# Causal self attention: row maxima of two heads in row pairs, one mask product for four diagonal blocks, short half last

**Trace summary.** The page is one execution under the profiler, slowest core; times in us unless marked ns, Lnnn a source line. Parts: engine busy times, 40 slices in busy tenths (PEclk is TensorE's granted clock), DMA queues, the critical chain, the costliest instruction groups (busy, mean ns, idle before and its releaser), DMA issues. The chain is left out here.

```text
span 3073.9 us, 38967 instructions
## 1 busy us (share of the span) xinstructions
PE 2586.8 (84%) x15252; PEld 906.6 (29%) x15252; DVE 2293.7 (75%) x3010; ACT 1593.1 (52%) x1749; POOL 73.5 (2%) x115
## 2 busy tenths in 40 slices
PE   5588888888888986889999999999999995199707
PEld 4111111111111112563343333334333332122205
DVE  4899999999999901536798998999899864265283
ACT  3867777777777794224444444444444452133302
POOL 3000000000000000001000000000000000000000
PEclk7579999999999998899999999999999997566858
DMA  7300000000000001103100000000000001200001
GB/s 164 108 1 1 1 1 1 1 1 1 1 1 1 1 1 42 55 1 111 61 1 1 26 23 4 22 26 1 4 22 27 4 4 37 67 1 1 10 0 35
DMA packets 42109, 67.08 MB, mean 22 GB/s; under 512 B 8135, under 2 KB 29618, under 8 KB 40424
## 3 DMA queue, kind: packets, MB, share of 16 engines
q1 hardware_dynamic: 38536, 49.24, 5.2%
q0 software_dynamic: 2816, 14.03, 1.6%
q10 hardware_dynamic: 576, 1.33, 0.2%
HBM read 44.55 MB, written 19.95 MB: 21 GB/s over the span
## 5 line engine op out<-in xcount | busy, mean ns | idle before, releaser
L812 ACT ACTIVATE probs<-bank 128x1024 f32<-128x1024 f32 (+1 forms) x816 | 788.1, 1021 | 232.2 <-PE bank L678 231.3
L778 DVE TENSOR_REDUCE cmax<-bank 128x1 f32<-128x493 f32 (+1 forms) x973 | 844.0, 920 | 63.0 <-PE bank L666 39.1
L1723 ACT ACTIVATE probs<-scores,pen 128x1024 f32<-128x1024 f32 (+1 forms) x408 | 454.6, 1114 | 519.6 <-PE scores L1538 491.8
L1633 DVE TENSOR_REDUCE cmax<-maxps 128x2 f32<-128x986 f32 (+1 forms) x563 | 497.9, 907 | 44.7 <-PE maxps L1518 43.2
L1652 DVE TENSOR_TENSOR sums<-sums,probs 128x1024 f32<-128x1024 f32 (+1 forms) x400 | 485.7, 1214 | 53.5 <-ACT probs L1723 51.0
L666 PE MATMUL bank<-K,Q 50*128 50x493 bf16 x1456 | 385.1, 384 | 87.4 <-DVE cmax L778 76.1
L1553 PE MATMUL scores<-probs,Vs 128*64 128x512 f32 (+1 forms) x1632 | 450.3, 631 | 1.2 <-ACT probs L1723 1.2
L690 PE MATMUL bank<-probs,V 128*9 128x512 f32 (+1 forms) x3264 | 435.1, 605 | 6.6 <-ACT Oraw L791 6.0
L678 PE MATMUL bank<-Q,K 50*128 50x512 bf16 (+1 forms) x1632 | 358.0, 386 | 11.3 <-ACT probs L812 8.2
L666 PEld LDWEIGHTS bank<-K,Q 50*128 50x128 bf16 x1456 | 94.4, 93 | 571.8 <-DVE cmax L778 548.8
L1535 PE MATMUL scores<-qH,kH 64*128 64x512 f32 x816 | 236.4, 541 | 2.7 <-DMA shift<-negmT 2.7
(11 more groups left out here) (273 smaller groups left out, 2163.6 us busy)
## 6 DMA issues: line engine op xcount, KB each, us to landing
v_dram<-probs SPq DMA_DIRECT2D x12, 768.0 KB, 3.9
K<-k_parts_dram SPq DMA_DIRECT2D x36, 200.1 KB
Vs<-v_dram POOLq DMA_DIRECT2D x3, 1664.0 KB, 6.9
Vs<-v_dram POOLq DMA_DIRECT2D x3, 1600.0 KB, 6.5
e_w<-in_L_ffn_w SPq DMA_DIRECT2D x16, 256.0 KB, 5.5
ctx_sb<-in_ctx SPq DMA_DIRECT2D x1, 2400.0 KB
ctx_sb<-in_ctx SPq DMA_DIRECT2D x12, 192.0 KB, 6.8
k_parts_dram<-k_parts SPq DMA_DIRECT2D x6, 384.0 KB, 9.0
```

The costliest lines, as they stand in the source:

```text
L778: nc.vector.tensor_reduce(cmax[:, u % 2, n:n + w], mp[:, bank_of(k):bank_of(k) + w, 0:MW], AX.X, ALU.max).then_inc(maxed, 1)
L812: nc.scalar.activation(probs[0:kn, T0 % 2, 2 * b:2 * b + 2, :], sp2[0:kn, n % 2, :, :], ACT.Exp, scale=scale).then_inc(probs_ready, 1)
L1633: nc.vector.tensor_reduce(cmax[:, u % 2, n:n + w], mp[:, b:b + w, 0:MW], AX.X, ALU.max).then_inc(maxed, 1)
L1723: nc.scalar.activation(probs[0:kn, T0 % PROBS, :, :], sp2[0:kn, T0 % 2, :, :], ACT.Exp, bias=T["pen"][0:kn, 1, t:t + 1], scale=scale).then ...
```

**Starting point.**

| What | us |
|---|---|
| measured time, median of 3 (3069.78 to 3073.29) | 3072.34 |
| the profiled execution, its time | 3076.0 |
| its span | 3073.9 |
| PE, DVE, ACT busy in the whole span | 2586.8, 2293.7, 1593.1 |
| first and last start of the maxima's reductions (L2063) | 2689.2, 2858.2 |
| first and last start of the exponentials (L2072) | 2711.0, 2886.1 |
| PE busy in 2860 to 2889, behind the last maximum (granted clock 0.89) | 24.05 of 29 |
| ACT busy in the same stretch | 20.50 of 29 |

**Reference program.**

```python
scores = jnp.einsum('bhqd,bhkd->bhqk', q, k) / jnp.sqrt(jnp.float32(HD))
causal = jnp.tril(jnp.ones((s, s), dtype=bool))
scores = jnp.where(causal, scores, -jnp.inf)
attn = jax.nn.softmax(scores, axis=-1)
y = jnp.einsum('bhqk,bhkd->bhqd', attn, v)
```

**Patch.** The maxima become jobs of four shapes. "diag" writes, for a pair of heads, one wide mask product into each of two banks and adds the eight diagonal blocks of 128 columns to it; one reduction takes both banks. "edge" holds the 384 unmasked columns of the fourth query block and the 128 of the second, and "full" the 512 earlier keys of two heads, in the same two banks. "mid" and "one" use the third bank. The maxima of a row are kept in up to three pieces and joined by the reduction that negates them. Jobs for two banks and for one alternate, and are spread over the score pairs by a table of costs. The last group of heads does its second half of the queries first and the short first half last.

```diff
@@ -1917,8 +1917,9 @@
     K2, Q2, V2, Oraw = T["K2"], T["Q2"], T["V2"], T["Oraw"]
     scale = float(HD0) ** -0.5
     RING = 4
+    UNITS = [(g, f) for g in range(NG - 1) for f in range(2)] + [(NG - 1, 1), (NG - 1, 0)]
     probs = m.sb("probs2", [P, RING, 2, HALF])
-    cmax = m.sb("cmax2", [P, 2, 16, 2])
+    cmax = m.sb("cmax2", [P, 2, 3, 2, 2, 4])
     negm = m.sb("negm2", [P, 2, 16])
     negmT = m.sb("negmT2", [16, 2, P], BF16)
     zeros = m.sb("zeros2", [P, HALF])
@@ -1938,60 +1939,98 @@
     negmT_ready = m.sem("s_negmT_ready")
     shift_ready = [m.sem(f"s_shift_ready{i}") for i in range(2)]
 
-    def entries(f):
+
+
+    COST = {"diag": 1.3, "edge": 1.3, "full": 1.25, "mid": 0.7, "one": 0.7, "shift": 0.5}
+
+    def jobs_of(v):
+
+        f = UNITS[v][1]
+        wide = [(kind, b, 0, 0) for b in range(2) for kind in ("diag", "edge")]
+        narrow = [("mid", 0, 0, i) for i in range(2)]
+        if f == 1:
+            wide += [("full", b, q, 0) for b in range(2) for q in range(2)]
+            narrow += [("one", b, q, i) for b in range(2) for q in range(2, 4) for i in range(2)]
         out = []
-        for x in range(8):
-            i = 4 * f + x % 4
-            if i < 4:
-                out += [(q, 0, (i + 1) * P, True, 0) for q in (x, x + 8)]
-            else:
-                out += [(q, 0, HALF, False, 0) for q in (x, x + 8)]
-                out += [(q, HALF, (i - 3) * P, True, 1) for q in (x, x + 8)]
-        return out + [None]
-
-    ENT = [(u, e) for u in range(NU0) for e in entries(u % 2)]
-    first = [next(n for n, (v, _) in enumerate(ENT) if v == u) for u in range(NU0)] + [len(ENT)]
-    PAIR = [(u, t, b) for u in range(NU0) for t in range(4 * (u % 2) + 4) for b in range(2)]
+        for n in range(max(len(wide), len(narrow))):
+            out += wide[n:n + 1] + narrow[n:n + 1]
+        return [(v,) + j for j in out] + [(v, "shift", 0, 0, 0)]
+
+    JOBS = [j for v in range(NU0) for j in jobs_of(v)]
+    two_banks = [j[1] in ("diag", "edge", "full") for j in JOBS]
+    before = [max((n for n in range(k) if two_banks[n] == two_banks[k]), default=None) for k in range(len(JOBS))]
+    shift_job = {j[0]: k for k, j in enumerate(JOBS) if j[1] == "shift"}
+    PAIR = [(v, t, b) for v in range(NU0) for t in range(4 * UNITS[v][1] + 4) for b in range(2)]
+    start_of = [next(n for n, (w, _, _) in enumerate(PAIR) if w == v) for v in range(NU0)]
+    spent = [sum(COST[j[1]] for j in JOBS[:k + 1]) for k in range(len(JOBS))]
+    lead = shift_job[0] + 9
+    rate = (spent[-1] - spent[lead - 1]) / (start_of[NU0 - 1] - 6)
+    until = []
+    for k in range(len(PAIR)):
+        n = sum(1 for c in spent if c <= spent[lead - 1] + (k + 1) * rate)
+        for v in range(1, NU0):
+            if k + 7 >= start_of[v]:
+                n = max(n, shift_job[v] + 1)
+        until.append(max(n, lead))
 
     with nc.Block() as block:
         @block.sync
         def _(sp):
             sp.dma_start(tri[:], A["tri16"].rearrange("s p q -> p s q")).then_inc(loaded, 16)
-            for u in range(NU0):
-                sp.wait_ge(negmT_ready, u + 1)
-                g, f = u // 2, u % 2
+            for v, (g, f) in enumerate(UNITS):
+                sp.wait_ge(negmT_ready, v + 1)
                 for i, base in enumerate(BASE):
                     for b in range(2):
                         sp.dma_start(Q2[base:base + 1, 2 * g + b, f * HALF:(f + 1) * HALF],
-                                     negmT[8 * i + 4 * b:8 * i + 4 * b + 4, u % 2, :]).then_inc(shift_ready[u % 2], 16)
+                                     negmT[8 * i + 4 * b:8 * i + 4 * b + 4, v % 2, :]).then_inc(shift_ready[v % 2], 16)
 
         @block.tensor
         def _(pe):
-            def entry(n):
-                u, e = ENT[n]
-                bank = n % 3
-                if n >= 3:
-                    pe.wait_ge(maxed, n - 2)
-                if e is None:
-                    pe.wait_ge(negm_ready, u + 1)
-                    nc.tensor.transpose(mp[0:16, bank, 0:P], negm[:, u % 2, :], T["ident"][:]).then_inc(mscored, 1)
+            def product(out, v, b, i, q, k0, w, start):
+                g, f = UNITS[v]
+                r = slice(BASE[i], BASE[i] + ROWS)
+                q0 = f * HALF + q * P
+                return nc.tensor.matmul(out, Q2[r, 2 * g + b, q0:q0 + P], K2[r, 2 * g + b, k0:k0 + w], start=start, stop=True,
+                                        skip_group_check=not start)
+
+            def job(k):
+                v, kind, b, q, h = JOBS[k]
+                off = UNITS[v][1] * HALF
+                if before[k] is not None:
+                    pe.wait_ge(maxed, before[k] + 1)
+                if kind == "shift":
+                    pe.wait_ge(negm_ready, v + 1)
+                    nc.tensor.transpose(mp[0:16, 2, 0:P], negm[:, v % 2, :], T["ident"][:]).then_inc(mscored, 1)
                     return
-                q, k0, w, diag, _ = e
-                pr, q0 = 2 * (u // 2) + q % 8 // 4, u % 2 * HALF + q % 4 * P
-                r = slice(BASE[q // 8], BASE[q // 8] + ROWS)
-                ins = nc.tensor.matmul(mp[:, bank, 0:w], Q2[r, pr, q0:q0 + P], K2[r, pr, k0:k0 + w], start=True, stop=True)
-                if diag:
-                    ins = nc.tensor.matmul(mp[:, bank, w - P:w], T["ident16"][:], tri[:, 0, :], start=False, stop=True,
-                                           skip_group_check=True)
+                if kind == "diag":
+                    for i in range(2):
+                        nc.tensor.matmul(mp[:, i, :], T["ident16"][:], tri[:, 0, :].unsqueeze(1).broadcast_to([P, 4, P]),
+                                         start=True, stop=True)
+                    for x in range(4):
+                        for i in range(2):
+                            ins = product(mp[:, i, x * P:(x + 1) * P], v, b, i, x, off + x * P, P, False)
+                elif kind == "edge":
+                    for i in range(2):
+                        product(mp[:, i, 0:3 * P], v, b, i, 3, off, 3 * P, True)
+                    for i in range(2):
+                        ins = product(mp[:, i, 3 * P:HALF], v, b, i, 1, off, P, True)
+                elif kind == "full":
+                    for i in range(2):
+                        ins = product(mp[:, i, :], v, b, i, q, 0, HALF, True)
+                elif kind == "mid":
+                    for x in range(2):
+                        ins = product(mp[:, 2, 2 * x * P:2 * (x + 1) * P], v, x, h, 2, off, 2 * P, True)
+                else:
+                    ins = product(mp[:, 2, :], v, b, h, q, 0, HALF, True)
                 ins.then_inc(mscored, 1)
 
             def score(n):
-                u, t, b = PAIR[n]
-                f = u % 2
+                v, t, b = PAIR[n]
+                g, f = UNITS[v]
                 c0 = max(0, t - 4 * f) * P
                 if n >= 2:
                     pe.wait_ge(probs_ready, n - 1)
-                pr = u // 2 * 2 + b
+                pr = 2 * g + b
                 for i in range(2):
                     r = slice(BASE[i], BASE[i] + ROWS)
                     ins = nc.tensor.matmul(sp2[:, n % 2, i, c0:HALF], K2[r, pr, t * P:(t + 1) * P],
@@ -2004,14 +2043,14 @@
 
             def weigh(n):
 
-                u, t, _ = PAIR[n]
-                f = u % 2
+                v, t, _ = PAIR[n]
+                g, f = UNITS[v]
                 c0 = max(0, t - 4 * f) * P
-                if t == 0 and u >= 1:
-                    pe.wait_ge(acc_free, u)
+                if t == 0 and v >= 1:
+                    pe.wait_ge(acc_free, v)
                 pe.wait_ge(probs_ready, n + 1)
                 for j in range(GH):
-                    ins = nc.tensor.matmul(acc[32 * j:32 * j + VW, c0:HALF], V2[:, t, 4 * (u // 2) + j, :],
+                    ins = nc.tensor.matmul(acc[32 * j:32 * j + VW, c0:HALF], V2[:, t, 4 * g + j, :],
                                            probs[:, (n - 1 + j // 2) % RING, j % 2, c0:HALF], start=(t == 0), stop=(t == 4 * f + 3),
                                            skip_group_check=True)
                 ins.then_inc(weighed, 2)
@@ -2019,61 +2058,71 @@
             pe.wait_ge(loaded, 16)
             pe.wait_ge(zer, 1)
             nc.tensor.matmul(acc[:], zeros[:, 0:P], zeros[:], start=True, stop=True)
-
-            lead = first[1] + 20
-            for n in range(lead):
-                entry(n)
-            n = lead
-            for k, (u, t, b) in enumerate(PAIR):
+            done = 0
+            while done < lead:
+                job(done)
+                done += 1
+            for k, (v, t, b) in enumerate(PAIR):
                 if (t, b) == (0, 0):
-                    pe.wait_ge(shift_ready[u % 2], 64 * (u // 2 + 1))
+                    pe.wait_ge(shift_ready[v % 2], 64 * (v // 2 + 1))
                 score(k)
-                while n < min(len(ENT), lead + (k + 1) * (len(ENT) - lead) // (len(PAIR) - 26)):
-                    entry(n)
-                    n += 1
```

(62 more changed lines are left out.)

**Effect.** The kernel needs nearly the same time, 0.37% less.

The changed kernel takes 3061.05 us (median of 20 runs, 3055.13 to 3067.62) and the kernel before 3072.69 us (20 runs, 3064.53 to 3084.32). The ratio is 0.9963, 95% interval 0.9953 to 0.9974: faster by 11.6 us, a little over half of the 21 us forecast, and inside the range near its upper end.

The account below looks back on a forecast made before the run. TensorE was taken as the bound: 51 us falling to 30, less up to 5, nets 16 us, about 20 at the granted clock; plus 2 to 3 and 2, less 3 for waits, about 21. Predicted 3051 us, between 3034 and 3063.

Parts of the forecast that it names:

- VectorE's fewer reductions: VectorE's 192 reductions, 99.3 us in a stage of about 200 us, become 112 larger ones; this matters little by itself.
- diagonal work: Product and mask work on TensorE's diagonal jobs, with edge and middle blocks after, falls from 51 us to 30 us.
- single products: On TensorE, 32 whole-width products now stand alone without a side-by-side partner, costing up to 5 us.
- the clock: TensorE's net gain of 16 us at a fast clock becomes about 20 us at the granted 0.69.
- a diagonal job of four blocks for two heads: After the change on TensorE, two wide masks cost 0.53 us and four pairs of 128 at most 0.64.
- whole-width pairs run side by side: On TensorE, two whole-width products of the two row halves take 0.32 us, the same as one alone.
- the masks break the pairs: A whole-array mask behind each diagonal product breaks all pairs; an entry costs 0.48 us at 512 columns, 0.32 at 128.
- waits of TensorE on the two shared banks: Some of TensorE's gain goes to waiting for the two shared banks, taken as 3 us.
- The way to the other side: Without a second buffer, TensorE waits for reductions before many of 48 two-bank jobs: 29 us, kernel 3080 us; slower 0.06.
- the short half last: At the stage's end, maxima spread over more pairs and the stretch without them halves: 2 to 3 us gained.
- The lead-in: The stretch ahead of the stage's first exponential saves about 2 us.

**Why the gain came, and why it was half of the forecast.**

**The main cause.** The kernel became 11.6 us faster because TensorE had 45.7 us less to do in the self attention, of which 29.7 us came back as waiting (both in the profiled executions). The change makes TensorE's work smaller by taking the mask products out from between the score products. A mask product takes all 128 rows of the array and a score product of a head 50 of them, and each change between the two kinds cost 0.10 to 0.11 us at the fast clock. The kernel before had 128 mask products of 128 columns, one behind each product on the diagonal, so about 256 changes in its work on the maxima; the changed one has 32 masks of 512 columns in 16 jobs and about 32 changes. TensorE's time on the maxima fell from 93.95 to 58.47 us. With each diagonal block masked by itself again, and nothing else changed, it was 95.00 us, and the kernel took 3119.07 us instead of 3061.05. With the same instructions, but two products ahead of each two masks and so half the changes, the kernel took 3078.78 us. The first of these is slower than even the kernel before (3072.69 us), for the most part because it keeps the waits that the change brought: TensorE is idle for 46.0 us of its stage, where it was 17.3 us in the kernel before.

By the Trainium skill's page "TensorEngine Tiling (Array Packing)", under "Key Properties", a change of the tiling mode drains TensorE. The traces agree in this: where 128-column products and masks alternate, each next instruction starts 0.16 us after the last and its weight load no earlier, while two masks in a row start 0.07 us apart. That a drain is the mechanism is not shown beyond that.

**What bounds the stage.** The forecast took TensorE as the bound and VectorE's fewer reductions as worth little. For the kernel before that held: TensorE was busy for 92% of the stage and waited for a reduction for 1.5 us in all. In the changed kernel it holds outside of the lead-in and four blocks of jobs, in which VectorE sets the pace. With the joined reductions cut into one per bank, VectorE had 4.0 us more to do and the kernel took 4.6 us more.

**The size of TensorE's saving.** The forecast had 51 us of diagonal work falling to 30 us, less 5 us for single products, which is 16 us at the fast clock, and 20 at the granted one (16 over its 0.69 would be 23). TensorE's busy time in the stage fell by 45.7 us, more than twice that. Of this 10.2 us were in matmuls that the change does not touch, since the granted clock rose from 0.67 to 0.77; the forecast kept it at 0.69. The maxima fell by 35.5 us. If the clock shortened them as it did the other matmuls, about 10 us of that are the clock's too, and 25 us are left for the new form of the jobs, near the forecast. So the term that was mis-sized is above all the clock. A second slip is smaller: a diagonal job of four blocks for two heads was priced at 1.17 us and took 0.85, as its eight products took 0.32 us and not 0.64.

**The reason given for it.** The forecast said that whole-width pairs run side by side and that the masks break the pairs. Both are so, but the pairs are the smaller part. An estimate from the traces: side by side, a pair of 128-column products saves 0.05 us, and a change of kind costs twice that; there were 64 such pairs on the diagonal to win, or some 3 us, and some 224 changes to save, or 22 to 25 us. The forecast's prices, read from whole steps of the trace, held both without parting them. Nor do the pairs have to be adjacent: with all products of one row half issued ahead of those of the other, they still ran side by side (0.34 us for the eight), and the kernel took 3061.29 us.

**The step that failed: the waits.** The forecast took 3 us for waits of TensorE on the two shared banks. Its idle time in the stage grew by 29.7 us, from 17.3 to 47.1. The way to the other side that the forecast named was TensorE standing before the next two-bank job until VectorE had read the last, 29 us in all. In size it came true, but it was not spread over the 48 two-bank jobs. TensorE was idle for 23.6 us in four blocks, in which 11 or 12 jobs stand between two score pairs, and for 9.7 us in the lead-in (4.0 before). The diff's demand for all jobs of a unit seven score pairs before its start puts the blocks there. In them ScalarE had nothing to do for 11.43, 10.90, 10.90 and 13.76 us. With the same jobs spread evenly, three of the four blocks were gone, TensorE's idle time fell to 31.7 us at nearly the same busy time (140.04 us), and the kernel took 3040.83 us. So three of the blocks cost 20.2 us, more than the 11.6 us that the change gained.

**The step with the wrong sign: the short half last.** The forecast gave it 2 to 3 us of gain. The stretch behind the last maximum did shrink, from 29.8 to 17.7 us. But with the long half last instead, the kernel took 3043.47 us, 17.6 us less than the changed one. Under the diff's rule the new order spreads the jobs thinner and makes three of the blocks larger (11, 11 and 12 jobs instead of 8, 5 and none). In the profiled execution with the long half last, the stage was 15.7 us shorter: 8.5 us were waits of TensorE and 7.3 us its busy time, at a granted clock of 0.82 instead of 0.77. Whether the new order would help or harm with the jobs spread evenly was not measured.

**The lead-in.** The forecast gave it 2 us. The stage's start to its first exponential took 26.3 us before (2684.62 to 2710.96) and 23.7 us after (2683.88 to 2707.58), so 2.6 us.

**The sum.** In the profiled executions the stage gained 16.0 us: 45.7 us less work for TensorE, 29.7 us more waiting. That the time lay within the forecast's range is in good part luck: TensorE's work fell by 26 us more than forecast and its waits grew by 27 us more, and the two misses nearly cancelled. The medians differ by 11.6 us; the kernel before ranges over 19.8 us between its runs, and its profiled one lay 3.3 us above its median.

**What to carry to other kernels.**

Products of a part of the array and products of all of it should be issued in groups, not in turn: here a mask behind each product cost 0.10 to 0.11 us for each change, and the granted clock was lower with it (0.66 with each block masked by itself, 0.77 with the wide masks). When side work is woven into an in-order engine's stream by a rate and a set of deadlines, work out how many jobs stand at each point; the rate must be steep enough to be ahead of every deadline, or the deadline turns into a block that runs at the speed of the engine behind it. A forecast of how much an engine saves should be followed by the question who sets the pace once it is faster. An order that shortens the end should be judged together with the deadlines that it moves.

**What the runs showed of the hardware that was not expected.**

- The granted clock of the stage did not follow TensorE's busy share. It was 0.67 at 92% busy before, 0.66 at 81% with each block masked by itself, 0.77 at 75% in the changed kernel and 0.82 at 78% with the halves in their old order. With the jobs spread evenly it was 0.77 at 82%. In the kernel before it was 0.50, the lower of the two levels (1.2 GHz), from 2711 to 2741 with TensorE 95% busy.
- In the changed kernel's first block the granted clock was at that lower level throughout (0.50 from 2708.3 to 2720), after 0.57 in the lead-in. The second block began near the upper level (0.96 from 2748.4 to 2750.7): a pair of 512 columns took 0.39 us, and then a single such product took 0.60, after TensorE had waited 0.91 us ahead of the one and 0.20 us ahead of the other:

```profile
2750.19 0.39 PE L1993 MATMUL maxps<-K2b,Q2b 50*128 50x512 bf16 x2 [0.91 <-DVE cmax L2106]
...
2750.78 0.60 PE L1993 MATMUL maxps<-K2b,Q2b 50*128 50x512 bf16 x1 [0.20 <-DVE cmax L2110]
```

The third and the fourth block went the same way, a round or two later. What sets the clock is not settled by these runs.

- The same 1130 matmuls of the stage cost 197.11 us of TensorE in one order and 160.70 us in another.
- One reduction over two banks takes 1.224 us and two over one bank 1.37 us if their times are added (2 x 0.686). Issued one behind the other they overlap in part and take 1.29 us together, so a joined reduction saves 0.07 us and not 0.15.
